# Beside a scan, the first layer's shared output is added from PSUM on VectorE, ScalarE's pieces are spread and delayed, and the row scatter is doubled up

**Trace summary.** One profiled execution on the slowest core, in us unless ns is written; L12 is line 12 of the kernel. 1 busy time (PEld: TensorE's weight loads), 2 busy tenths in 40 slices (PEclk: granted clock), 3 DMA queues, 4 the chain that ended last, 5 costly groups with the idle time before them and its releaser, 6 DMA issues. The chain is left out here.

```text
span 2402.1 us, 18775 instructions
## 1 busy us (share of the span) xinstructions
PE 1959.0 (82%) x5107; PEld 901.3 (38%) x5107; DVE 1415.0 (59%) x1962; ACT 855.9 (36%) x1392; POOL 989.3 (41%) x889
## 2 busy tenths in 40 slices
PE   8837678788787795599999973889599999999990
PEld 2212233233233341144444432445255555555540
DVE  6869988888887878797888844654010111111113
ACT  5545545364544444555656420110011111111110
POOL 0057766666575665887777731211400000000005
PEclk9968889899898997799999985999799999999995
DMA  5044354302203004368687645211654555455536
GB/s 185 22 194 105 140 110 107 112 5 99 89 8 153 1 14 155 138 225 339 224 305 277 215 153 189 68 50 58 242 179 152 180 180 166 160 179 180 175 123 214
DMA packets 100992, 352.50 MB, mean 147 GB/s; under 512 B 15200, under 2 KB 15200, under 8 KB 82464
## 3 DMA queue, kind: packets, MB, share of 16 engines
q1 hardware_dynamic: 93216, 326.21, 39.7%
q0 software_dynamic: 7680, 25.17, 3.1%
HBM read 288.29 MB, written 63.05 MB: 146 GB/s over the span
## 5 line engine op out<-in xcount | busy, mean ns | idle before, releaser
L561 POOL TENSOR_TENSOR work<-work,big 128x512 f32<-128x512 f32 x512 | 658.5, 1291 | 265.7 <-DVE bank L608 263.9
L474 PE MATMUL bank<-work,ident 128*128 128x512 f32 x928 | 536.9, 693 | 226.5 <-DVE work L592 175.9
L608 DVE TENSOR_TENSOR_SCAN bank<-bank,work 128x512 f32<-128x512 f32 x512 | 624.9, 1221 | 137.5 <-ACT bank L528 88.9
L528 ACT ACTIVATE bank<-work,An 128x512 f32<-128x512 f32 x512 | 345.9, 691 | 256.2 <-DVE work L592 253.1
L474 PEld LDWEIGHTS bank<-work,ident 128*128 128x128 f32 x928 | 179.5, 216 | 521.6 <-DVE work L592 333.7
L592 DVE TENSOR_TENSOR work<-bank,big 128x512 f32<-128x512 f32 x512 | 343.9, 672 | 9.1 <-PE bank L474 8.8
L1655 POOL DMA_INDIRECT W<-ys_d,slot x32 | 33.9, 1059 | 644.4 <-PEq L1642 634.9
L1612 PE MATMUL bank<-Y,big 128*128 128x512 f32 x528 | 263.6, 596 | 0.0
L1195 DVE SCALAR_TENSOR_TENSOR work<-work,bank 128x352 f32<-128x352 f32 (+1 forms) x63 | 36.6, 581 | 329.0 <-ACT work L1185 328.9
L957 PE MATMUL bank<-W,work 128*128 128x512 f32 x384 | 198.6, 622 | 0.0
L1173 ACT COPY work<-bank 128x512 f32<-128x512 f32 x63 | 36.9, 585 | 396.9 <-PE bank L1158 396.9
(11 more groups left out here) (249 smaller groups left out, 2252.8 us busy)
## 6 DMA issues: line engine op xcount, KB each, us to landing
big<-bc_d SPq DMA_DIRECT2D x64, 1024.0 KB, 6.7
work<-gate SPq DMA_DIRECT2D x39, 704.0 KB, 4.2
work<-up SPq DMA_DIRECT2D x39, 704.0 KB, 4.1
W<-gate SPq DMA_DIRECT2D x24, 1024.0 KB, 4.9
W<-up SPq DMA_DIRECT2D x24, 1024.0 KB, 5.5
W<-down SPq DMA_DIRECT2D x24, 1024.0 KB, 5.4
work<-down SPq DMA_DIRECT2D x39, 512.0 KB, 3.8
work<-xs_d SPq DMA_DIRECT2D x63, 256.0 KB, 4.4
```

Of the source, the lines that this page charges most:

```text
L474: nc.tensor.matmul(YS[:, :], ident[:, :], hC[ring(g * NS + u[0])], start=v == 0, stop=v == len(units[g]) - 1).then_inc(sum_done, 1)
L528: nc.scalar.activation(H[i % 4][:, :], delta[g % 2], ACT.Exp, scale=An[vb // B][:, g % NJ, i:i + 1]).then_inc(dA_done, 1)
L561: nc.gpsimd.tensor_tensor(dBu[i % 2], du[g % 2], Bb[:, i, :], ALU.mult).then_inc(dBu_done, 1)
L608: nc.vector.tensor_tensor_scan(H[i % 4][:, :], H[i % 4][:, :], dBu[i % 2], 0.0, ALU.mult, ALU.add).then_inc(scan_done, 1)
```

**Starting point.**

- median of 3 runs: 2396.59 us (2393.4 to 2399.49)
- profiled execution: 2404.08 us, its span 2402.1 us
- busy: TensorE / VectorE / ScalarE / GpSimd: 1959.0 / 1415.0 / 855.9 / 989.3 us
- mean granted clock of TensorE: 0.903 of full speed
- the scans, L608: 512, mean 1221 ns
- products with C, L592: 512, mean 672 ns

**Reference program.**

```python
x = x + mixer0(ctx, z=layernorm(x))          # 512 channels, 16 states, recurrence over 512 steps
x = x + ffn0(layernorm(x))                   # top-1 of 8 experts (inner 512) + a shared expert (512)
x = x + mixer1(ctx, z=layernorm(x))
x = x + ffn1(layernorm(x))                   # top-2 of 8 experts (inner 352) + a gated shared expert (1408)

def mixer(ctx, z):                           # per batch
    u = silu(conv4(in_proj(ctx)) + b); dt, B, C = split(x_proj(u))
    delta = softplus(dt_proj(dt) + dt_b)
    state = state * exp(delta * A) + delta * u * B      # 16 states per channel
    return ((state * C).sum(states) + D * u) * silu(z)

def ffn0(x):
    e = argmax(x @ router); score = sigmoid(max(x @ router))
    xs = x * score
    return silu(xs @ gate[e]) * (xs @ up[e]) @ down[e] + silu(x @ sg) * (x @ su) @ sd
```

**Modification.**

- Shared output: ScalarE's copy, the store to sh_d and the next stage's reload and addition go; VectorE adds the bank to X as soon as the product is done. The normalised rows are stored instead (xn_d).
- ScalarE: softplus in four steps instead of three; in the shared batches its side pieces (not the gates) are issued two states later.
- Scatter: rows are reloaded from xn_d, scaled by the score and scattered two tiles a state, instead of being normalised from X one tile a state. Experts start 9 states sooner, with 23 tiles instead of 24. The clearing of the row buffers moves to the first states.
- Next stage: four gather buffers instead of two, weights in three parts by columns, expert tiles from slot 24 instead of 21.

```diff
         self.tiles = self.choices * T + E - 1
-        self.tiles += (self.tiles % 2, 0)[k]
...
-                    if vb < 2 and n == 20:
-                        sp.wait_ge(hC_done, g * NS + i)
-                        zeros(vb)
+                    if g == 0 and i < 2:
+                        zeros(i)
...
                         act.wait_ge(t_done, g + 1)
-                        nc.scalar.activation(logp, expo, ACT.Ln, bias=1.0)
                         nc.scalar.activation(poly, expo, ACT.Square, bias=pbias[:, 0:1], scale=3.0 ** -0.5).then_inc(sq_done, 1)
                         nc.scalar.activation(du[j % 2], expo, ACT.Relu, bias=pbias[:, 1:2], scale=-1.0)
+                    if step == 3:
+                        nc.scalar.activation(logp, expo, ACT.Ln, bias=1.0)
                         act.wait_ge(sq_done, g + 1)
                         nc.scalar.activation(poly, poly, ACT.Identity, bias=pbias[:, 2:3]).then_inc(sp_l, 1)
...
-                for step in range(3):
+                for step in range(4):
                     prep(0, step)
                 side.before("act", act)
+                done = 0
...
-                    if y_at[g] + 3 <= i <= y_at[g] + 5 and g < GROUPS - 1:
+                    if y_at[g] + 3 <= i <= y_at[g] + 6 and g < GROUPS - 1:
                         prep(g + 1, i - y_at[g] - 3)
-                    side.step("act", act, vb, n)
+                    if vb <= B:
+                        side.gate("act", act, vb, *divmod(n, NS))
+                    while done <= s - (2 if vb <= B else 0):
+                        side.step("act", act, *divmod(done, NJ * NS))
+                        done += 1
...
-                if not last or n < NS:
+                if name != "act":
                     self.gate(name, eng, b, *divmod(n, NS))
...
+                        used = b * NJ - NJ + (j + 1 if j else 0)
+                        self.past(eng, "xtr_done", used)
+                        self.past(eng, "xn_out", used * 16)
                     nc.scalar.activation(self.zth, v, ACT.Tanh).then_inc(self.S["zt_done"], 1)
...
+                    done = {(2, 3): 0, (3, 3): 1, (NJ, 1): NJ - 2, (NJ, 7): NJ - 1}.get((r, m))
+                    if done is not None:
+                        past(dve, "d_done", t0 + done + 1)
+                        nc.vector.tensor_tensor(X[:, t0 + done, :], X[:, t0 + done, :], self.TB[:, :], ALU.add).then_inc(S["added"], 1)
...
+                self.past(dve, "xn_out", (t0 + r) * 16)
...
-                                                        (self.TB, "yo_done", 0), (self.G, "x_done", 1))):
+                                                        (self.TB, "added", 0), (self.G, "x_done", 1))):
...
-                def copy_y(r):
-                    past(act, "d_done", t0 + r + 1)
-                    past(act, "htr_done", t0 + min(r + 2, NJ))
-                    nc.scalar.copy(self.yo, self.TB[:, :]).then_inc(S["yo_done"], 1)
...
-                    if r == NJ and m == 1:
-                        copy_y(NJ - 2)
-                    if r == NJ and m == 7:
-                        act.wait_ge(S["y_out"], (t0 + NJ - 1) * 16 + 1)
-                        copy_y(NJ - 1)
 
             def sync(self, sp, b, t0, n, at):
-                for r, m in at:
-                    for tile in ([r - 2] if m == 5 and 2 <= r else []) + ([NJ - 1] if r == NJ and m == 7 else []):
-                        self.past(sp, "yo_done", t0 + tile + 1)
-                        sp.dma_start(sh_d[t0 + tile], self.yo).then_inc(self.S["y_out"], 16)
+                for tile in ([0] if n == self.START - 1 else []) + [r + 1 for r, m in at if m == 6 and r < NJ - 1]:
+                    self.past(sp, "xn_done", t0 + tile + 1)
+                    sp.dma_start(xn_d[t0 + tile], self.xn).then_inc(self.S["xn_out"], 16)
...
-            SCATTER, READY, ROOM_BACK = (5, 1), (5, 20), (5, 23)
-            FIRST = {"sp": (5, 20), "pe": (5, 25), "act": (5, 25), "dve": (5, 25)}
+            SCATTER, ROOM_BACK = (5, 1), (5, 14)
+            FIRST = {"sp": (5, 12), "pe": (5, 16), "act": (5, 16), "dve": (5, 16)}
...
-            def scatter(self, name, eng, t):
-                if name == "act" and 0 <= t < T:
+            def scatter(self, name, eng, k):
+                late = {"sp": 0, "act": 1, "pool": 2}.get(name)
+                if late is None:
+                    return
+                for t in range(max(0, 2 * (k - late)), min(T, 2 * (k - late) + 2)):
                     if t == 0:
                         eng.wait_ge(self.routed, 1)
-                    if t >= 8:
-                        eng.wait_ge(self.out_done[t % 8], 16)
-                    nc.scalar.activation(self.rows[t % 8], X[:, t, :], ACT.Identity, bias=nbz[:, t, 0:1],
-                                         scale=rstdx[:, t, 0:1]).then_inc(self.row_done, 1)
-                if name == "pool" and 0 <= t - 2 < T:
-                    t -= 2
-                    if t == 0:
-                        eng.wait_ge(self.routed, 1)
-                        eng.wait_ge(self.cleared, 1)
-                    eng.wait_ge(self.row_done, t + 1)
-                    nc.gpsimd.indirect_dma_start(
-                        out=xs_d[0][:, :], out_offset=bass.IndirectOffsetOnAxis(ap=slot[:, 0, t:t + 1].bitcast(U32), axis=0),
-                        in_=self.rows[t % 8], in_offset=None).then_inc(self.out_done[t % 8], 16)
+                    if name == "sp":
+                        if t == 0:
+                            self.past(eng, "xn_out", 16 * T)
+                        if t >= 8:
+                            eng.wait_ge(self.out_done[t % 8], 16)
+                        eng.dma_start(self.rows[t % 8], xn_d[t]).then_inc(self.row_in[t % 8], 16)
+                    if name == "act":
+                        eng.wait_ge(self.row_in[t % 8], t // 8 * 16 + 16)
+                        nc.scalar.activation(self.rows[t % 8], self.rows[t % 8], ACT.Copy,
+                                             scale=wgt[:, 0, t:t + 1]).then_inc(self.row_done, 1)
+                    if name == "pool":
+                        if t == 0:
+                            eng.wait_ge(self.cleared, 1)
+                        eng.wait_ge(self.row_done, t + 1)
+                        nc.gpsimd.indirect_dma_start(
+                            out=xs_d[0][:, :], out_offset=bass.IndirectOffsetOnAxis(ap=slot[:, 0, t:t + 1].bitcast(U32), axis=0),
+                            in_=self.rows[t % 8], in_offset=None).then_inc(self.out_done[t % 8], 16)
...
-            PER_FRONT, ROUTE, FIRST = 5, 15, 21
-            w_in = [sem(f"f1_weights_in{c}") for c in range(3)]
+            PER_FRONT, ROUTE, FIRST = 5, 15, 24
+            WIDE = ((0, 2), (2, 6), (6, NF))
+            w_in, dw_in = [sem(f"f1_weights_in{c}") for c in range(3)], sem("f1_down_in")
             r_in = sem("f1_router_in")
-            sh_in, ga_in = [sem(f"f1_shared_in{q}") for q in range(2)], [sem(f"f1_gathered{q}") for q in range(2)]
-            C = {a: sem("fr_" + a) for a in ("sum_done x_done stat_done mean_done root_done z_done tanh_done silu_done v_done "
+            ga_in = [sem(f"f1_gathered{q}") for q in range(4)]
...
-                        if ROUTE <= s < FIRST:
+                        if ROUTE <= s < ROUTE + 6:
...
-                    def load(t):
-                        at_least(sp, C["sum_done"], t - 1)
-                        sp.dma_start(sh_b[t % 2], sh_d[t]).then_inc(sh_in[t % 2], 16)
-
                     def keep(t):
                         sp.wait_ge(C["xn_done"], t + 1)
                         sp.dma_start(xn_d[t], xn[t % 2]).then_inc(xn_out[t % 2], 16)
 
-                    for t in range(NJ):
-                        load(t)
-                        if t == 1:
-                            sp.dma_start(rw[:, 0:DK * NL].rearrange("p (c e) -> p c e", c=DK),
-                                         w["router"].rearrange("(c p) e -> p c e", p=P)).then_inc(r_in, 16)
-                            src = w["shared_gate_up"].rearrange("(c p) f -> p c f", p=P)
-                            for c, (lo, hi) in enumerate(((0, FS), (FS, 2 * FS))):
-                                sp.dma_start(sgu[:, :, lo:hi], src[:, :, lo:hi]).then_inc(w_in[c], 16)
-                            sp.dma_start(sdw, w["shared_down"].rearrange("(c p) n -> p c n", p=P)).then_inc(w_in[2], 16)
-                    for b in range(B):
-                        for r in range(NJ):
-                            keep(b * NJ + r)
-                            if b < B - 1:
-                                load((b + 1) * NJ + r)
+                    sp.dma_start(rw[:, 0:DK * NL].rearrange("p (c e) -> p c e", c=DK),
+                                 w["router"].rearrange("(c p) e -> p c e", p=P)).then_inc(r_in, 16)
+                    src = w["shared_gate_up"].rearrange("(c p) f -> p c f", p=P)
+                    for c, (lo, hi) in enumerate(WIDE):
+                        for o in (0, FS):
```

(72 more changed lines are left out.)

**Effect.** Change in run time: -3.5%.

The changed kernel takes 2311.10 us (median, 2309.41 to 2318.93) against 2396.85 us, a ratio of 0.9649 [0.9624, 0.9675]: 85.7 us or 3.5% faster. The spans of the two profiled executions differ by 92.2 us (2402.1 and 2309.9); the old kernel's scan stage alone ended 7 us earlier in another execution of the same code, so a stretch read from one trace is good to a few microseconds. Timed again beside the experiments, the old kernel took 2395.07 us in one session and 2399.19 us in the other, so a difference between runs of two sessions is good to some 4 us.

A forecast was written before the change was run, and what follows sets the result against it. VectorE was taken to set the scan's pace over 512 states, idling mostly for ScalarE. Terms -29, -12, -19, -7 and -13 sum to -80 us; forecast 2320 us, range 2290 to 2362, faster 0.94.

The forecast's parts named there:

- the shared batches: Scan beside shared-expert work: about 40 of VectorE's 61 us of waits for ScalarE go, sixteen additions cost 11; net -29 us.
- the delay: ScalarE's shared pieces issued two states later: with softplus split and copy and store dropped, removes about 40 of 61 us.
- the fronts and the routing wait: Next stage: additions leaving the chain and shorter front waits, -7; three shared slots largely covering the 23.8 us row wait, -13.
- The additions: Sixteen additions on VectorE in the scan, at 0.69 us each, cost +11 us.
- The softplus in four steps: Softplus split over four states in the scan: one of three remedies together removing about 40 of VectorE's 61 us of waits.
- The drain behind the scan: 21.6 us between last scan product and next stage: experts nine states sooner and one tile fewer end with the scan, -12.
- The scatter: Two tiles scattered a state, which loads GpSimd: looks neutral; stalling the scan was part of the way to end slower.
- The opening of the next stage: Third tile's addition waited 19.2 us for a reload queued behind the weights; that reload disappears, -19 us.

**Why the prediction was right, and where it was not.**

The forecast was 2320 us, range 2290 to 2362; measured 2311.1. The main cause of the 85.7 us is that VectorE and TensorE no longer stand idle at a few places where a transfer, a copy or leftover work held them: a copy and store of the shared output inside the scan (50.2 us when put back on a kernel without the delay), a reload queued behind weights (19.5 us when moved alone in the old kernel), and expert rows that were not there yet (20.8 us when the expert tiles start at slot 21 again). These prices are good to some 4 us, were taken on different kernels and do not add up to the 85.7 us.

That the sum of the forecast's terms, -80, lies so near the 85.7 is in part luck: the shared batches gave 9.5 us less than forecast, the fronts and the routing wait 14.7 us more. (2396.6 less 80 would be 2317; the forecast of 2320 is 3 us off its own sum.)

**The shared batches of the scan: -29 forecast, -19.5 measured.** The forecast was that issuing ScalarE's pieces two states later, the softplus in four steps and the dropped copy and store take away about 40 of VectorE's 61 us of waits for ScalarE, against +11 for sixteen additions on VectorE. Both sizes came out: the waits fell by 42.7 us and VectorE's busy time rose by 10.8. VectorE in batches 1 to 4, its waits summed from one trace of each kernel, in us:

| kernel | length | busy | waits for ScalarE | for TensorE | for GpSimd |
|---|---|---|---|---|---|
| before | 665.2 | 556.3 | 61.6 | 22.7 | 22.6 |
| changed, softplus in three steps, no delay | 632.9 | 567.0 | 9.1 | 31.3 | 23.1 |
| changed, no delay | 628.6 | 567.5 | 4.5 | 32.6 | 21.5 |
| changed | 645.7 | 567.1 | 18.9 | 34.3 | 23.1 |
| changed, no delay, copies and stores put back | 675.7 | 569.4 | 41.0 | 40.7 | 22.1 |

From row to row, dropping copies and stores, with the additions in their place and the smaller edits beside them, gave 32.3 us, the fourth step of the softplus 4.3, and the delay took 17.1 back.

**Two steps failed. The additions were charged their length only, but they also wait for TensorE's product (12.6 us), and VectorE's waits for TensorE rose by 11.6. And the delay, counted as a gain, is a loss:** without it the kernel took 2295.39 us, 15.7 less. With it the gate's product waited 18.9 us for a tanh issued two states later, and the exponentials that it was to free were free without it: of the three remedies, dropping copies and stores alone brought VectorE's waits for ScalarE down to 9.1 us.

What had eaten ScalarE's lead was the copy and its store, and the old kernel's trace shows how. Of the 40.5 us that its scans waited for ScalarE in these batches, 37.9 fell in ten waits, each right behind a copy before which ScalarE had stood idle for 4.7 to 9.1 us, in nine of the ten for TensorE. The 21.1 us of the gate's product fell in three waits, each behind a tanh that had to wait 4.3 to 4.6 us until the store had landed, because it overwrites the same buffer, and then 1.28 us for a table load. One of the ten copies, and the scan behind it (start, duration, work, idle before):

```profile
440.60 0.58 ACT L1023 COPY work<-bank 128x512 f32<-128x512 f32 x1 [8.64 <-PE bank L957]
...
441.81 1.23 DVE L608 TENSOR_TENSOR_SCAN bank<-bank,work 128x512 f32<-128x512 f32 x1 [5.43 <-ACT bank L528]
```

So the late pieces went with the copies, and the delay had nothing left to free. ScalarE's other shared pieces still waited 75.8 us for TensorE without the delay, but it had time for them: it waited another 195.7 us for VectorE.

**The softplus in four steps** was one of the three remedies lumped into that term. On the kernel without the delay it is worth 14.7 us (2310.08 in three steps). Where it acts can be read in the changed kernel's timeline, ScalarE and VectorE between two exponentials (start, duration, work, idle before):

```profile
1339.44 0.71 ACT L527 ACTIVATE bank<-work,An 128x512 f32<-128x512 f32 x1
1340.17 1.28 ACT L514 ACT_TABLE_LOAD   x1
...
1341.46 0.63 ACT L514 ACTIVATE work<-work 128x512 f32<-128x512 f32 x1
1342.00 0.70 ACT L516 ACTIVATE work<-work,pbias 128x512 f32<-128x512 f32 x1
1342.72 1.28 ACT L527 ACT_TABLE_LOAD   x1
...
1344.02 1.91 ACT L527 ACTIVATE bank<-work,An 128x512 f32<-128x512 f32 x3
1344.74 1.23 DVE L611 TENSOR_TENSOR_SCAN bank<-bank,work 128x512 f32<-128x512 f32 x1 [2.75 <-ACT bank L527]
```

The logarithm swaps the activation table and the next exponential swaps it back, so no exponential starts for 4.6 us even in four steps, and a scan waits 2.75 us. In three steps the square and the clip, 0.73 us each here, stand in the same gap: over 27 groups of the scan its median is 5.80 us in three steps and 4.56 in four, both without the delay. The gain is spread over all batches (4.3 us in batches 1 to 4, 6.5 in 5 to 7), and which scans it helped was not traced further.

**The drain behind the scan: -12 forecast, -15.0 measured, by the wrong cause in part.** The forecast named the earlier start and the dropped tile. With the earlier start and the double scatter undone, 23 tiles kept, the drain was 10.2 us for 9.0 and the time 2309.73: the early start is worth nothing. What is left of the change there is chiefly the dropped tile; it was not put back alone.

**The scatter: neutral forecast.** Batch 5 became 10.2 us longer (9.5 of it went when the double scatter and the early start were undone together) and batches 6 and 7 became 8.1 us shorter; in the time it is neutral.

**The opening of the next stage: -19 forecast for the reload, -22.6 measured,** with the additions of the first front in it, which the forecast had put into its -7 for additions and fronts. With only the queue order changed in the old kernel, the opening (first load to first shared matmul) fell from 62.3 to 43.5 us, so the place behind the weights was the cause of 18.8 us; the other 3.8 were not isolated. The Trainium skill, page "DMA: Bandwidth & Descriptors", section "Queues, rings and completion order", says that each DMA engine consumes descriptors in ring order; the trace agrees, with the 19.24 us that the addition of the third reload waited when it was queued behind the weights, and no wait when it was queued ahead.

**The fronts and the routing wait: -20 forecast (-7 and -13), -34.7 measured (224.3 + 630.4 to 209.4 + 610.6), the term that was most undersized.** Three more shared slots filled 20.5 us of the 23.8 us wait for scattered rows. The forecast counted 13 for that, since the wait would be largely covered and three expert tiles left alone at the end would give some back; undoing the slots cost 20.8 us, so these tiles cost next to nothing. The rest, about 14 us, lies in the shared slots ahead of the experts: with the slots alone undone they still took 209.6 us for the old 224.3, the long wait in both. The waits of TensorE for the fronts fell there from 14.4 to 5.1 us, and its mean granted clock in these slots, the long wait left out, was 0.98 for 0.95 of the full 2.4 GHz. Which edit brought that (the additions gone from the fronts, four gather buffers for two, the weights in three parts) was not isolated by a run.

**What to carry to other kernels.**

When an in-order engine loses its lead, look first for a wait inside its stream that can go altogether, such as a copy whose input is late or a buffer held until a store lands; issuing the work later, here, only moved the wait to the engine that needs it. Work that moves to another engine brings its waits along, not its length alone. Look at seams between stages for small loads queued behind large ones, and fill a wait for routed data with independent work from the other end of the stage. A change made of several parts should be tried part by part: here one part cost 15.7 us inside a gain of 85.7.

**What the runs showed of the hardware.**

Each logarithm beside exponentials cost two table loads of 1.28 us, one before it and one before the next exponential or tanh; the Trainium skill, page "ScalarE: Activation LUTs", section "What ACT_TABLE_LOAD costs", gives about 1283 ns for the load, and the trace agrees. The same page of the Trainium skill adds a drain of about 1380 ns to each switch; here the load starts 0.02 us after the exponential's end (1340.17 after 1339.44 + 0.71) and the logarithm 0.01 us after the load, so no such drain shows.
